# Graph steps of a GNN kernel: 64x64 product blocks, three of them crossed, with two half-height ScalarE moves each

## The edit

Every product of the graph step except the turns is made of two 64x64 products, one for each half of the partitions, in place of one of 128x128. Those of types 1 to 3 are crossed: features in partitions 0 to 63 give results in partitions 64 to 127 of `p_w`, and the other way round. ScalarE's bias move of each of these becomes two moves of 64 partitions that put the halves back in place. On TensorE the second type product now stands ahead of the product into `p_z` and of the turn of the state, and the third right behind the product into `p_r`, ahead of those into `p_i` and `p_z`. A semaphore increment (`settle`) stands ahead of most pairs. The semaphore counts follow (seven increments of `s_wb` a chunk in place of four).

```diff
+            def halves(out, k, rows, start, stop, crossed=False, waited=True):
+                if waited:
+                    settle(pe, s_tick)
+                for u in range(2):
+                    at = slice(u * D, (u + 1) * D)
+                    to = slice((1 - u) * D, (2 - u) * D) if crossed else at
+                    mm = pe.matmul(out[to], lhsT=m.wT[at, k, at], rhs=rows[at], start=start, stop=stop)
+                return mm
...
-                    pe.matmul(p_r[:], lhsT=m.wT[:, HR, :], rhs=f, start=True, stop=False)
-                    pe.matmul(p_n[:], lhsT=m.wT[:, HN, :], rhs=f, start=True, stop=True)
+                    halves(p_r, HR, f, True, False)
+                    halves(p_n, HN, f, True, True, waited=False)
...
-                    pe.matmul(p_m[h][:], lhsT=m.wT[:, WK, :], rhs=gT[:, h], start=True, stop=True).then_inc(s_w, 1)
+                    halves(p_m[h], WK, gT[:, h], True, True).then_inc(s_w, 1)
                     transform(j, h, 1)
+                if live(j, C):
+                    transform(j, h, 2)
                 if live(j - 1, C):
                     if not is_below(j - 1, 1):
                         pe.wait_ge(s_dif, 2 * (j - 1))
-                    pe.matmul(p_z[:], lhsT=m.wT[:, HZ, :], rhs=f, start=True, stop=False)
+                    halves(p_z, HZ, f, True, False)
...
-                if live(j, C):
-                    transform(j, h, 2)
                 if live(j - 1, C):
                     pe.wait_ge(s_scan, 4 * j)
-                    pe.matmul(p_r[:], lhsT=m.wT[:, IR, :], rhs=agg, start=False, stop=True).then_inc(s_gates, 1)
+                    halves(p_r, IR, agg, False, True).then_inc(s_gates, 1)
+                if live(j, C):
+                    transform(j, h, 3)
+                if live(j - 1, C):
                     if not is_below(j - 1, 1):
                         pe.wait_ge(s_f, j - 1)
-                    pe.matmul(p_i[:], lhsT=m.wT[:, IN, :], rhs=agg, start=True, stop=True).then_inc(s_gates, 1)
-                    pe.matmul(p_z[:], lhsT=m.wT[:, IZ, :], rhs=agg, start=False, stop=True).then_inc(s_gates, 1)
-                if live(j, C):
-                    transform(j, h, 3)
+                    halves(p_i, IN, agg, True, True).then_inc(s_gates, 1)
+                    halves(p_z, IZ, agg, False, True, waited=False).then_inc(s_gates, 1)
 
             def transform(c, h, k):
                 if k > 1:
-                    pe.wait_ge(s_wb, 4 * c + k)
+                    pe.wait_ge(s_wb, 7 * c + 1 + 2 * (k - 1))
                 elif not is_below(c, 1):
-                    pe.wait_ge(s_wb, 4 * c)
-                pe.matmul(p_w[:], lhsT=m.wT[:, WK + k, :], rhs=gT[:, h], start=True, stop=True).then_inc(s_w, 1)
+                    pe.wait_ge(s_wb, 7 * c)
+                halves(p_w, WK + k, gT[:, h], True, True, crossed=True).then_inc(s_w, 1)
...
-                nc.scalar.activation(wb[:, k - 1], p_w[:], ACT.Identity, bias=m.bias[:, B_K + k:B_K + k + 1]).then_inc(s_wb, 1)
+                for u in range(2):
+                    at, to = slice((1 - u) * D, (2 - u) * D), slice(u * D, (u + 1) * D)
+                    nc.scalar.activation(wb[to, k - 1], p_w[at], ACT.Identity, bias=m.bias[at, B_K + k:B_K + k + 1]).then_inc(s_wb, 1)
```

More of the change, by code:

```diff
@@ L1445, in choose @@
             def choose(c, h, k):
-                dve.wait_ge(s_wb, 4 * c + k + 1)
+                dve.wait_ge(s_wb, 7 * c + 2 * k + 1)
                 if k > 1:
```

## What the kernel has to compute

```python
def step(feat, _):
    transformed = jnp.einsum('nd,khd->knh', feat, W) + b[:, None, :]   # 4 edge types, 64 x 64 each
    msgs = transformed[etypes, src]
    a = jax.ops.segment_sum(msgs, dst, num_segments=num_nodes)
    feat = _gru_cell(a, feat, w_ih, w_hh, b_ih, b_hh)
    return (feat, None)

def _gru_cell(a, feat, w_ih, w_hh, b_ih, b_hh):
    gi = a @ w_ih.T + b_ih
    gh = feat @ w_hh.T + b_hh
    i_r, i_z, i_n = jnp.split(gi, 3, axis=-1)
    h_r, h_z, h_n = jnp.split(gh, 3, axis=-1)
    r = jax.nn.sigmoid(i_r + h_r)
    z = jax.nn.sigmoid(i_z + h_z)
    n = jnp.tanh(i_n + r * h_n)
    return (1.0 - z) * n + z * feat
```

## Baseline

| what | value |
|---|---|
| median of 3 runs (lowest to highest) | 6164.74 us (6162.84 to 6168.23) |
| lowest of the runs, beside the span of the profiled execution | 6162.84 us, 6162.9 us |
| TensorE matmul busy | 4111.3 us (67%) |
| VectorE busy | 4254.2 us (69%) |
| ScalarE busy | 2813.6 us (46%) |
| GpSimd busy | 4064.9 us (66%) |
| the four graph steps, first to last gather | 2245.6 to 4443.0 us |
| type products 1 to 3 (line 1358), 1176 TensorE instructions | 609.6 us |
| bias moves of types 1 to 3 (line 1397), 588 ScalarE instructions | 400.5 us |

### One profiled run, no edit

One profiled execution on the slowest core, in us unless ns is written; L12 is line 12 of the kernel. 1 busy time (PEld: TensorE's weight loads), 2 busy tenths in 40 slices (PEclk: granted clock), 3 DMA queues, 4 the chain that ended last, 5 costly groups with the idle time before them and its releaser, 6 DMA issues. The chain is left out here.

```text
span 6162.9 us, 69925 instructions
## 1 busy us (share of the span) xinstructions
PE 4111.3 (67%) x13096; PEld 2028.6 (33%) x13096; DVE 4254.2 (69%) x6220; ACT 2813.6 (46%) x4941; POOL 4064.9 (66%) x3983
## 2 busy tenths in 40 slices
PE   0029899877777759897997998799968871113221
PEld 0014444444443334443443444344434430001110
DVE  4768899888888857776776777677756655556431
ACT  1346667676777745554554555444433331220000
POOL 4877777743333367766775777577557757774777
PEclk9999999999999979999999999899989995555555
DMA  4876555454545444443443444354445552223331
GB/s 136 288 253 215 192 179 177 155 169 148 165 148 163 149 139 121 124 122 99 122 122 100 121 121 124 105 140 136 137 103 150 145 132 78 77 78 94 99 97 53
DMA packets 689523, 843.31 MB, mean 137 GB/s; under 512 B 171078, under 2 KB 327213, under 8 KB 689396
## 3 DMA queue, kind: packets, MB, share of 16 engines
q1 hardware_dynamic: 556664, 715.00, 35.3%
q0 software_dynamic: 129648, 125.85, 10.9%
q10 hardware_dynamic: 3084, 1.14, 0.1%
HBM read 420.11 MB, written 425.30 MB: 137 GB/s over the span
## 5 line engine op out<-in xcount | busy, mean ns | idle before, releaser
L415 POOL DMA_INDIRECT step_g<-f_rows,lab_i x1568 | 1562.8, 997 | 657.8 <-issue 469.8
L799 POOL DMA_INDIRECT nd_g<-h_and_label,src_i x392 | 413.9, 1056 | 573.4 <-ACT sgn_t L1032 465.2
L1450 DVE COPY_PREDICATED step_p_m<-step_mask,step_wb 128x512 f32<-128x512 uint8 x588 | 411.8, 700 | 349.4 <-ACT step_wb L1397 309.7
L1358 PE MATMUL step_p_w<-step_gT,wT 128*128 128x512 f32 x1176 | 609.6, 600 | 6.2 <-ACT step_wb L1397 6.2
L776 POOL DMA_INDIRECT nd_xg<-in_x,dst_i x392 | 438.2, 1118 | 190.5 <-issue 119.1
L2000 POOL DMA_INDIRECT out<-attend_o,last_i x392 | 411.4, 1049 | 179.4 <-issue 118.9
L415 POOL DMA_INDIRECT typed_g<-h_rows,lab_i x392 | 403.0, 1028 | 189.4 <-issue 119.2
L790 POOL DMA_INDIRECT h_and_label<-slot,lab_at x392 | 428.5, 1093 | 134.1 <-issue 127.1
L415 POOL DMA_INDIRECT logits_g<-h_rows,lab_i x392 | 371.9, 949 | 153.2 <-issue 119.2
L1397 ACT ACTIVATE step_wb<-step_p_w,bias 128x512 f32<-128x512 f32 x588 | 400.5, 681 | 131.7 <-PE step_p_w L1358 131.7
L1108 DVE SCALAR_TENSOR_TENSOR nd_pre<-nd_p_n,bias,nd_rg 128x512 f32<-128x512 f32 x392 | 293.2, 748 | 170.8 <-ACT nd_rg L975 129.7
(11 more groups left out here) (280 smaller groups left out, 9940.4 us busy)
## 6 DMA issues: line engine op xcount, KB each, us to landing
f_rows<-nd_ro SPq DMA_DIRECT2D x294, 256.0 KB, 3.7
h_rows<-nd_cen SPq DMA_DIRECT2D x98, 512.0 KB, 3.8
step_mask<-masks SPq DMA_DIRECT2D x392, 128.0 KB
step_fT<-f_turned SPq DMA_DIRECT2D x196, 256.0 KB
f_turned<-step_fn SPq DMA_DIRECT2D x147, 256.0 KB, 2.0
f_rows<-step_rows SPq DMA_DIRECT2D x147, 256.0 KB
h_and_label<-nd_hx SPq DMA_DIRECT2D x49, 528.0 KB
f_rows<-nd_h SPq DMA_DIRECT2D x49, 512.0 KB, 3.1
```

Of the source, the lines that this page charges most:

```text
L415: nc.gpsimd.indirect_dma_start(out=g[:, c % RING, j, :], out_offset=None, in_=table, in_offset=bass.IndirectOffsetOnAxis(ap=idx[:, 8 * c + ...
L799: nc.gpsimd.indirect_dma_start(out=g[:, c % 2, j, :], out_offset=None, in_=m.ht, in_offset=bass.IndirectOffsetOnAxis(ap=m.src_i[:, 8 * c + ...
L1358: pe.matmul(p_w[:], lhsT=m.wT[:, WK + k, :], rhs=gT[:, h], start=True, stop=True).then_inc(s_w, 1)
L1450: nc.vector.copy_predicated(p_m[h][:], mask[:, h, k], wb[:, k - 1]).then_inc(s_sel, 1)
```

## A guess before measuring

The prediction took a chain through p_z, ScalarE's tanh and third wb, and VectorE's update and scans as the bound. It added 0.62 and 0.65 us, 1.27 us times 196 chunks or 249 us, giving 6415 us, range 6270 to 6680.

## Measured

Run time went up by 9.5%.

The changed kernel takes 6743.56 us (median of 4 runs, 6737.32 to 6749.09) against 6163.79 us for the kernel before, run beside it: a ratio of 1.0955, 95% interval 1.0942 to 1.0968, 580 us slower, or 2.96 us for each of the 196 chunks (4 steps of 49). The forecast was slower, but 6415 us with a range that ended at 6680 us.

A forecast was written before the change was run, and what follows sets the result against it.

The forecast's parts named there:

- The chain through the tanh and the third wb move closes the loop, not TensorE's work: Graph step's chunk, 10.82 us: p_r, p_i, p_z, sigmoid, tanh, third wb, last choice, update and next scans close the loop.
- ScalarE needs the same time for 64 partitions as for 128, and the third pair adds 0.62 us a chunk: ScalarE's doubled wb moves: a 64-partition copy takes 568 ns; the third pair, behind the tanh, adds about 0.62 us per chunk.
- ScalarE has idle time for the other two pairs: ScalarE's wb moves in a chunk: idle time takes in two of the three doubled pairs, so they add nothing.
- The reordering costs half of up to 1.3 us a chunk, as a third product ahead of p_z: TensorE, third transform ahead of p_i and p_z: up to 0.86 us plus half of that; about half taken, 0.65 us.
- the term that the prediction had as its upper bound: TensorE ahead of p_z: the third transform puts up to 0.86 us there, the distance of two products in the old order.
- Blocks cost nothing if they overlap, and with no overlap 7500 us: TensorE's 64x64 blocks: perfect overlap gives 6286 us; none gives some 18 us a chunk and a time past 7500 us.
- passes that hold each other up: TensorE: the two passes of each float32 product may delay the next block, up to 0.86 us ahead of p_z.
- The way to a faster kernel that the forecast allowed for: Overlapping blocks clear p_r and p_z early; chain shrinks to GpSimd's 10.26 us a chunk, 6055 us; chance of faster 0.06.

## Looking back

### Why the prediction was right in direction and wrong in size

The main cause of the 580 us is TensorE's new order: with the order of the products put back and all else of the change kept, the kernel was only 176 us slower than before, so 404 of the 580 us go with the order. In the changed kernel the second and third type products, moved forward, close a chain through ScalarE's in-order program and its doubled moves: in all 28 chunks from 2300 to 2700 us the third product starts 0.14 to 0.15 us behind the end of the second pair of moves, about 1.2 us later than TensorE alone would let it (2608.99 us in one chunk at full clock), and p_i and p_z stand behind it. On top of this TensorE's clock falls (150 us). The order alone, in the kernel before, costs 204 us. No run moved only one of the two products.

- **The chain through the tanh and the third wb move closes the loop, not TensorE's work: right for the kernel before, incomplete for the changed one.** With each of the three moves cut in two and nothing else changed, the kernel lost 0.78 us a chunk, and the trace has the loss at the one behind the tanh. In the changed kernel TensorE stood idle for 28.28 of the 100 us from 2300 to 2400, against 8.44 us before, and the kernel was slower; but there the chain also runs through ScalarE's first and second pairs.
- **ScalarE needs the same time for 64 partitions as for 128, and the third pair adds 0.62 us a chunk: right, a little low.** With the moves cut in two and nothing else changed, the loss was 152 us, 0.78 us a chunk. A half move takes 683 ns, a whole one took 681. From the start of the third move to that of the gT copy it was 1.40 us in that run (2603.17 to 2604.57), against 0.57 us before (2719.36 to 2719.93). The whole move of 0.67 us had overlapped with the copy behind it; a pair took 1.38 us and did not, and the 0.62 us left that out.
- **ScalarE has idle time for the other two pairs: wrong in the new order.** It holds in the old order: with crossed blocks and all three pairs the loss was 176 us, 24 us above the 152 us of paired moves alone. In the new order the first pair holds up the second type product, that one the turn of the state, and the turn the rows copy, which stands ahead of the second pair on ScalarE. ScalarE's 1.53 us of idle time ahead of the first sigmoid was used up.
- **The reordering costs half of up to 1.3 us a chunk, as a third product ahead of p_z: the step that failed.** It charged 0.65 us for the product's own time and nothing for what the product waits for. In the changed kernel the own time was about 0.20 us: from the start of the third product to the sigmoid on p_z it was 2.12 us, where p_i alone had taken 1.92 us before. The wait was about 1.2 us: the third product started 2.19 us behind the product into p_r (2606.80 to 2608.99), where the next product had started after 0.96 us, because the second pair of moves ended only then. That pair was late because the second type product waited 2.01 us for the first pair, the turn of the state stood behind that product, and the rows copy behind the turn; the move of this product was priced at nothing. With whole products and the order alone it was the other way round: most of the 204 us was the third product's own time (0.86 of about 1.1 us a chunk, the term that the prediction had as its upper bound), and the wait little over 0.1 us.
- **Blocks cost nothing if they overlap, and with no overlap 7500 us: they overlap.** With every product but the turns in straight 64x64 blocks, single moves and the old order, the kernel lost 11 us. The Trainium skill, TensorEngine Tiling (Array Packing), section Key Properties, says that different tiles can execute products in parallel; the trace agrees, with a crossed and a straight product in 1.03 us for both (2608.99 to 2610.02), against 1.71 us for two whole products in a row. The forecast allowed for passes that hold each other up; with crossing in the old order p_z was as early as before, 2.83 us from the start of the input product into p_r to the sigmoid on p_z, against 2.88 us.
- **TensorE's clock was not in the sum.** In the changed kernel TensorE stands idle for 2.0 and 1.1 us ahead of the second and third type products in a chunk at full clock, and in the stretch from 2617 to 2623 us its granted clock is 0.50. With two products run twice in those gaps, the clock stayed at 1.00 and the kernel took 6589.24 us, 150 us less. The Trainium skill, TensorE: Matmul & The Clock Gate, section What's actually happening, says that the throttled state is the default and that activity releases it; by that rule more work can make the kernel faster, and the run agrees.

The sum, by steps from one run to the next: the order alone 204 us; straight blocks on top of it 55 us (new order, straight blocks and single moves lost 259 us); crossing and paired moves on top of that, with TensorE's clock kept up by the two products run twice, 171 us (that kernel lost 430 us); the clock 150 us (580 less 430). Together 580 us. These are prices in this sequence, as the order is worth 204 us in one kernel and 404 in the other, and the third step changes three things at once. The last step is a lower bound for the clock, as the repeated products may cost something themselves; it is little, as a chunk (one tanh to the next) took 12.97 us with them and 12.99 us without them at full clock.

The timelines of the changed kernel and the one before add up nearly the same way: in a chunk at full clock 1.2 us of wait for the second pair, 0.2 us for the third product itself and 0.84 us for the third pair (1.41 us from its start to the gT copy, against 0.57) make about 2.3 us, where the chunk grew by 2.17 us (10.82 to 12.99), and the clock adds 0.73 us on average (13.70 less 12.97). The forecast had 0.65 and 0.62 us in place of all this. (Its sum, 6164.74 and 249 us, comes to 6414 us rather than 6415.)

In the old order blocks were worth 11 us, and crossing with paired moves 165 us (176 less 11). Why blocks cost 44 us more in the new order was not isolated; the traces suggest the turn of the state, which there stands in the chain with a switch from blocks to turns ahead of it and one back behind it. Nor was it isolated how the 171 us of crossing and paired moves come about: at full clock three pairs in the chain would add 2.1 us a chunk, and the overlap of crossed with straight products gives back 1.3 us of it (1.25 instead of 1.86 us from the start of the second type product to the turn, 1.03 instead of 1.74 from the third to p_z, the longer ones from the run with straight blocks and single moves in the new order), which leaves 0.8 us, or 157 us. That agrees, but it is argued from starts in two timelines, not shown by a run.

The way to a faster kernel that the forecast allowed for, overlap that shortens the chain to GpSimd's 10.26 us a chunk, did not show: in the old order TensorE was less busy with crossed blocks and paired moves than with paired moves alone (79.92 against 89.47 us of the same 100 us), and the loss was 176 us and not below 152 us.

### What to carry to other kernels

When an instruction is moved forward on an in-order engine, price both what it takes and what it waits for: everything behind it now waits too, and each engine that alternates with it can close a chain. Idle time on an engine is only room for more work if it stays where it is after the change; follow one period from a copy to the same copy of the next one through all engines. In this kernel packing products into free blocks brought nothing, as TensorE's own time did not end last, and the moves that put the pieces in place cost full price for half the partitions.

### What the hardware showed that was not expected

- Two float32 products of 512 columns, one straight and one crossed, each as two 64x64 blocks, took 1.03 us together (from the start of the first to that of the next product), against 1.71 us in a row; a lone straight product in two blocks kept the 0.86 us of the whole one.
- Adding 392 products of the graph steps' size (two for each of 196 chunks) made the kernel 150 us faster, by keeping the granted clock at 1.00 where the 50 us windows of the changed kernel from 2600 to 2900 us had 0.84 to 0.92. In the old order with the same blocks and moves it stayed at 1.00 too.
- Products on different blocks did not start in the order of the program. With crossing and all else of the change but in the old order, the trace has the crossed third type product starting 0.82 us ahead of the straight product into p_z that stands before it in TensorE's program, in all 34 chunks from 2300 to 2700 us.
- The switch from a 128x128 turn to 64x64 products took 0.59 us from start to start, against 0.43 us with 128x128 products behind the turn. The Trainium skill, TensorEngine Tiling (Array Packing), section Key Properties, says that changing the mode drains TensorE; these 0.16 us agree, and with straight blocks alone, in the old order, all the switches of a run together cost no more than 11 us at the end.
